# One kernel for four stacked blocks: the sparse sums run two products a step, half of the soft-MoE head moves into the recurrence

## The diff under test

The sparse sums run one half pair a step for the first 32 steps as before and then a whole pair a step (four products of 256 columns), so that they end at step 143; the two halves of one expert share a PSUM bank and experts alternate between two banks. From step 148 on the tokens 0 to 127 of each batch (their states are complete) are transposed, normalised and turned into logits inside the recurrence: VectorE takes the inverse roots by an integer guess and three Newton steps, ScalarE drains the logits to SBUF, and steps 175 to 222 carry two logit products of 512 columns each. Every step also gets one to three products of 256 columns whose result nothing reads. The soft-MoE phase keeps tokens 128 to 255 of each batch. The expert table for the biases shrinks from 128 columns per expert to one, read with stride 0. The state at the start comes from a tensor loaded in the first stage, and loads for the fourth block move to batch 2.

```diff
+def inverse_root(dve, ch, out, v, tmp):
+    ch.link(dve.tensor_scalar(out.bitcast(I32), v.bitcast(I32), -0.5, 1597463007.0, ALU.mult, ALU.add))
+    yield
+    for _ in range(3):
+        ch.link(dve.tensor_tensor(tmp, out, v, ALU.mult))
+        yield
+        ch.link(dve.scalar_tensor_tensor(tmp, tmp, -0.5, out, ALU.mult, ALU.mult))
+        yield
+        ch.link(dve.scalar_tensor_tensor(out, tmp, 1.5, out, ALU.add, ALU.mult))
+        yield
...
 # phase_gru
+    FREE = 148
+    LOGIT_AT = FREE + 27
-        h_init = sb("h_init", [P, KC, B])
-            sp.dma_start(h_init[:, :, :], A["cond_chan"].rearrange("(c p) n -> p c n", p=P)).then_inc(s["load"], 16)
...
 # GpSimd
-            for i in range(S):
-                value(i)
-                if MU_AT <= i < MU_AT + 3 * NSLOT // MU:
-                    slots(i - MU_AT)
+            for pair in range(E3 * NSC):
+                value(2 * pair)
+                value(2 * pair + 1)
...
+                if pair >= MU_FROM and pair % 2 == 0 and (pair - MU_FROM) // 2 < 3 * NSLOT // MU:
+                    slots((pair - MU_FROM) // 2)
...
 # TensorE
+            def early_tokens(d):
+                if 0 <= d < 2:
...
+                    for b in (2 * d, 2 * d + 1):
+                        for c in range(KC):
+                            p = pe.transpose(bank[SPARSE_BANK[d]][...], k.steps[:, 1:1 + P, c * B + b, 2], k.ident[:, :])
...
+                if 16 <= d < 16 + B:
...
+                    for c in range(KC):
+                        p = pe.transpose(bank[SPARSE_BANK[b % 2]][...], k.normed[:, 2 * b, c * P:(c + 1) * P], k.ident[:, :])
...
+                m = t - LOGIT_AT
+                if 0 <= m < 3 * B * 4:
...
+                    for n in (2 * third, 2 * third + 1):
+                        c, (u, v) = n // 3, PAIRS[n % 3]
+                        p = pe.matmul(bank[SPARSE_BANK[g % 2]], k.unit_parts[:, u, c, 2 * b * P:(2 * b + 1) * P], k.mu_parts[v][:, c, q * 512:(q + 1) * 512],
+                                      start=(n == 0), stop=(n == 5))
...
+            def keep_warm(t, times):
+                spare = bank[R_BANK[(t // BLK + 1) % 2]][:, D:2 * D]
+                for _ in range(times):
+                    pe.matmul(spare, w_hh[:, 0, 0, 0:P], w_hh[:, 0, 1, 0:D], start=False, stop=False, skip_group_check=True)
...
                 next(following, None)
 
-                pair, c = t // 2, t % 2
...
-                for part in range(2):
-                    p = pe.matmul(bank[SPARSE_BANK[c]][:, 0:D], k.hot[:, 0, n, c * P:(c + 1) * P], values[:, pair % RING, part, :],
-                                  start=(n == 0 and part == 0), stop=(n == NSC - 1 and part == 1))
...
+                if t < 2 * NSC:
+                    sparse(t // 2, (t % 2,))
+                elif t - NSC < E3 * NSC:
+                    sparse(t - NSC, range(KC))
+                else:
+                    early_tokens(t - FREE)
+                if 2 * NSC <= t < NSC + E3 * NSC or LOGIT_AT <= t < LOGIT_AT + 3 * B * 4:
+                    keep_warm(t, 1)
+                elif t < S - 1:
+                    keep_warm(t, 3)
...
 # ScalarE, each step, behind the tanh
+                early_tokens(t - FREE)          # copies, squares, and the drains of 128x512 logits
...
 # VectorE, each step, ahead of the wait for r
+                early_tokens(t)                 # moments, shift, norm, inverse roots, low parts, maxima of the logits
...
 # phase_moe_experts, TensorE
-                for j in range(2):
-                    for c in range(KC):
-                        t = pe.transpose(bank[b][...], k.steps[:, 1 + j * P:1 + (j + 1) * P, c * B + b, 2], k.ident[:, :])
+                for c in range(KC):
+                    t = pe.transpose(bank[STATE_BANK[b]][:, c * P:(c + 1) * P], k.steps[:, 1 + P:1 + 2 * P, c * B + b, 2], k.ident[:, :])
...
             channels(0)
-            channels(1)
-            for g in range(NL):                 # NL = 8
-                logits(0, g)
-                if g < NT - 2:
-                    channels(g + 2)
+            for q in range(NQ):                 # NQ = 4
+                logits(0, q)
+            for b in range(1, B):
+                channels(b)
...
 # in each batch: ahead(0) to ahead(7) becomes ahead(0) to ahead(3)
-                        pe.matmul(..., pick_e[r * HE:r * HE + 32 + E2, 4 * q + 2 * a + r, :], b2_parts[...],
+                        pe.matmul(..., pick_e[r * HE:r * HE + 32 + E2, 4 * q + 2 * a + r:4 * q + 2 * a + r + 1].broadcast_to([32 + E2, SL]), b2_parts[...],
...
 # phase_moe_experts, VectorE
             unit_lo(0)
...
+            for _ in inverse_root(dve, ch, rstd[:, others], var[:, others], tmp[:, others]):
+                pass
+            shifted(1)
+            drain(0, 0)
+            normed(1)
+            shifted(2)
+            drain(0, 1)
+            normed(2)
+            shifted(3)
+            drain(0, 2)
+            normed(3)
+            drain(0, 3)
             maxima(0)
+            for b in range(1, B):
+                unit_lo(b)
```

More of the change, by code:

```diff
@@ L1065, in late_tensors, with phase_gru @@
     k.mu_parts = [sb("mu_hi", [P, KC, NSLOT], F16), sb("mu_lo", [P, KC, NSLOT], F16)]
-def phase_gru(k, A):
+    k.slot_out = sb("slot_out", [P, 2, E2, D], F16)
+    k.normed = sb("normed", [P, NT, D + HE])
+    k.junk = sb("junk", [P, NT, D])
+    k.unit_parts = k.x_chan[:, :, :].rearrange("p c t -> p (c t)").bitcast(F16).rearrange("p (a c t) -> p a c t", a=2, c=KC)
+    head = k.slot_out[:, 0, 0:4, :].rearrange("p e d -> p (e d)").bitcast(F32)
+    k.gamma, k.beta = head[:, 0:D], head[:, D:2 * D]
+    k.scale2 = sb("scale2", [P, 1])
+    k.l2 = sb("l2", [P, 2, B])
+    k.chunk_top = sb("chunk_top", [P, B, 8])
+    k.even_top = sb("even_top", [P, B])
+    k.even_neg = sb("even_neg", [P, B])
+    k.even_logit = [k.steps[:, :, :, :].rearrange("p t g r -> p (t g r)")[:, 0:NSLOT], k.junk[:, :, :].rearrange("p i d -> p (i d)"),
+                    k.w_both[:, 0:NSLOT], k.mu_inv[:, :]]
+def inverse_root(dve, ch, out, v, tmp):
[8 more added lines that the diff above has]
+        yield
+def phase_gru(k, A, over):
     nc, bank = k.nc, k.bank
@@ L1091, in phase_gru @@
         w_base = sb("w_base", [P, KC, D])
+        stats = sb("stats_e", [P, B, 6])
+        mv = sb("mv_e", [P, B, 2])
+        spread = sb("spread_e", [P, B])
+        rstd = sb("rstd_e", [P, B])
+        sqsum = sb("sqsum_e", [P, B])
+        tmp = sb("tmp_e", [P, B])
+        squares = sb("squares_e", [P, D])
         s = {n: k.sem("gru_" + n) for n in
-             "hot init bias load wcat r_sum n_sum z_sum r n n_in hi state lo val pair half sparse_hi sparse_out base inv unit mu_hi mu_lo".split()}
+             "hot init bias wcat r_sum n_sum z_sum r n n_in hi state lo val pair sparse_hi sparse_out base inv unit mu_hi mu_lo ln_load beta xt xc shifted norm ut uhi ulo sq l2 log drain chain".split()}
+        nc.clear_and_free_semaphores(over)
         block = ctx.enter_context(nc.Block())
@@ L1179, in recurrent, with sparse @@
                 return pe.matmul(out, w, state, start=False, stop=last, skip_group_check=True)
+            def sparse(pair, cs):
+                e, n = pair // NSC, pair % NSC
+                pe.wait_ge(s["val"], 2 * pair + 2)
+                if e == 0 and 2 * n >= EARLY_HOT:
+                    pe.wait_ge(s["hot"], 2 * n + 2 - EARLY_HOT)
+                if n == 0 and e >= 2:
+                    pe.wait_ge(s["sparse_out"], KC * (e - 1))
+                for c in cs:
+                    for part in range(2):
+                        p = pe.matmul(bank[SPARSE_BANK[e % 2]][:, c * D:(c + 1) * D], k.hot[:, 0, n, c * P:(c + 1) * P], values[:, pair % RING, part, :],
+                                      start=(n == 0 and part == 0 and c == 0), stop=(n == NSC - 1 and part == 1), skip_group_check=True)
+                    if c == KC - 1:
+                        p.then_inc(s["pair"], 1)
@@ L1230, in sparse_out, with early_tokens @@
             def sparse_out(e, c):
[L1232 to L1236, removed]
+                act.wait_ge(s["pair"], NSC * (e + 1))
+                act.activation(k.w_cat[:, 0, c, (e + 1) * D:(e + 2) * D], bank[SPARSE_BANK[e % 2]][:, c * D:(c + 1) * D], ACT.Copy, scale=CSC / GSC).then_inc(s["sparse_hi"], 1)
+            def early_tokens(d):
+                if 0 <= d < B:
+                    act.wait_ge(s["xt"], d // 2 * 2 + 2)
+                    act.activation(k.junk[:, d, :], bank[SPARSE_BANK[d // 2]][:, d % 2 * D:(d % 2 + 1) * D], ACT.Copy).then_inc(s["xc"], 1)
+                if 16 <= d < 16 + B:
+                    b = d - 16
+                    act.wait_ge(s["ut"], b + 1)
+                    act.activation(k.unit_parts[:, 0, :, 2 * b * P:(2 * b + 1) * P], bank[SPARSE_BANK[b % 2]][:, b // 2 * D:(b // 2 + 1) * D].rearrange("p (c n) -> p c n", c=KC),
+                                   ACT.Copy).then_inc(s["uhi"], 1)
+                if 20 <= d < 20 + B:
+                    b = d - 20
```

(143 more changed lines are left out.)

254 lines of the change are left out of this document (123 added, 131 removed).

## What the kernel has to compute

```python
# third block: h = GRU(cond, x);   x = x + soft_moe(h)
def cell(h, x):
    gi = x @ W_ih + b_ih
    gh = h @ W_hh + b_hh
    r, z = sigmoid(i_r + h_r), sigmoid(i_z + h_z)
    n = tanh(i_n + r * h_n)
    return (1.0 - z) * n + z * h          # 256 steps, each needs the one before

mean, var = moments(h)                      # per token, over D
x_ln = (h - mean) / sqrt(var + 1e-5) * gamma + beta
x_n = l2norm(x_ln) * scale
logits = einsum('bnd,des->bnes', x_n, l2norm(mu, axis=0))       # 256 x 2048 per batch
dispatch = softmax(logits, over tokens); combine = softmax(logits, over the 2048 slots)
slot_in = einsum('bnd,bnes->besd', x_ln, dispatch)
slot_out = gelu(slot_in @ W1 + b1) @ W2 + b2
x = x + einsum('bsd,bns->bnd', slot_out, combine)

# fourth block: 8 experts; per expert a sum of 2048 weighted entries scattered into a 256 x 256 matrix
vals = routing @ (softmax(expert_atom_weights) @ atoms * sigmoid(importance))
contrib = segment_sum((xt[:, cols] * vals).T, rows, num_segments=256)
```

## Where the time went without the edit

| | before |
|---|---|
| time, median of three runs | 898.66 us (897.64 to 898.9) |
| profiled execution, own time | 898.18 us |
| profiled execution, span | 896.4 us |
| TensorE busy | 822.7 us (92%) |
| VectorE busy | 550.2 us (61%) |
| ScalarE busy | 384.9 us (43%) |
| GpSimd busy | 179.6 us (20%) |
| first scan of the recurrence, last scan | 180.4 us, 601.1 us |

### Profiler output for the unedited kernel

The page is one execution under the profiler, slowest core; times in us unless marked ns, Lnnn a source line. Parts: engine busy times, 40 slices in busy tenths (PEclk is TensorE's granted clock), DMA queues, the critical chain, the costliest instruction groups (busy, mean ns, idle before and its releaser), DMA issues. The chain is left out here.

```text
span 896.4 us, 31783 instructions
## 1 busy us (share of the span) xinstructions
PE 822.7 (92%) x13000; PEld 596.1 (67%) x13003; DVE 550.2 (61%) x2114; ACT 384.9 (43%) x1679; POOL 179.6 (20%) x365
## 2 busy tenths in 40 slices
PE   6677897899999999999999999986699999988998
PEld 4566544677787787778787778753266565756654
DVE  7999789655556554444444444447666657466487
ACT  5777566533333333333333333333535363544411
POOL 1000000022322226664222222237000000000100
PEclk9999799955555555555555555557799999999999
DMA  9500000000000000000000000003000001010000
GB/s 293 180 1 0 1 0 1 9 8 4 3 3 4 3 4 3 3 3 3 4 3 3 3 3 3 4 9 129 13 12 7 20 2 23 2 24 1 2 24 24
DMA packets 20684, 18.85 MB, mean 21 GB/s; under 512 B 13210, under 2 KB 18570, under 8 KB 20107
## 3 DMA queue, kind: packets, MB, share of 16 engines
q1 hardware_dynamic: 20392, 17.01, 6.2%
q10 hardware_dynamic: 162, 0.01, 0.0%
HBM read 13.87 MB, written 1.05 MB: 17 GB/s over the span
## 5 line engine op out<-in xcount | busy, mean ns | idle before, releaser
L1179 PEld LDWEIGHTS psum<-parts,w_hh_parts 128*128 128x128 f16 x8192 | 241.0, 104 | 91.7 <-DVE parts L1283 89.9
L1179 PE MATMUL psum<-parts,w_hh_parts 128*128 128x4 f16 (+1 forms) x8192 | 261.2, 168 | 4.4 <-DVE parts L1283 2.5
L1123 POOL TENSOR_SCALAR values<-hot,w_ih 128x256 f16<-128x256 f16 x256 | 122.2, 479 | 266.7 <-DVE parts L1287 217.7
L1221 PE MATMUL psum<-values,hot 128*128 128x256 f16 x512 | 170.2, 436 | 0.0
L1241 ACT ACTIVATE r_gate<-psum 128x8 f32<-128x8 f32 x256 | 46.1, 180 | 237.8 <-PE psum L1179 237.8
L1280 DVE TENSOR_TENSOR_SCAN n_in<-r_gate,psum 128x24 f32<-128x24 f32 x256 | 52.1, 204 | 125.4 <-ACT r_gate L1241 125.2
L1283 DVE TENSOR_TENSOR_SCAN parts<-k_gate,steps 128x24 f16<-128x24 f32 x256 | 54.6, 213 | 82.8 <-ACT steps L1248 82.8
L615 PE MATMUL psum<-w,w_ih_parts 128*128 128x64 f16 (+2 forms) x612 | 89.3, 306 | 0.7 <-PEq L627 0.7
L1221 PEld LDWEIGHTS psum<-values,hot 128*128 128x128 f16 x512 | 75.7, 181 | 0.0
L367 PE MATMUL psum<-hit,ones_bf 128*128 128x64 bf16 x1024 | 48.4, 199 | 18.1 <-DVE hit L482 18.0
L1246 ACT ACTIVATE k_gate<-psum 128x8 f32<-128x8 f32 x256 | 46.3, 181 | 37.5 <-PE psum L1179 0.2
(11 more groups left out here) (340 smaller groups left out, 1233.9 us busy)
## 6 DMA issues: line engine op xcount, KB each, us to landing
w<-in_w_dram SPq DMA_DIRECT2D x2, 1024.0 KB, 10.1
mu_unit<-in_mu_dram SPq DMA_DIRECT2D x1, 2048.0 KB, 16.4
bw<-in_bw_dram SPq DMA_DIRECT2D x2, 1024.0 KB, 19.0
moe_w<-in_moe_w_dram SPq DMA_DIRECT2D x2, 1024.0 KB, 6.2
x_tok<-in_x_dram SPq DMA_DIRECT2D x4, 256.0 KB, 4.1
x_chan<-in_x_chan_dram SPq DMA_DIRECT2D x1, 1024.0 KB, 8.8
mu_unit<-hot SPq DMA_TRANSPOSE x64, 2.4
out_dram<-junk SPq DMA_DIRECT2D x8, 128.0 KB, 1.7
```

What stands on the lines that cost most here:

```text
L1123: pool.tensor_scalar(values[:, pair % RING, part, :], k.hot[:, 1, n, :], gated_parts[:, part, n, e:e + 1], 0.0, ALU.mult, ALU.add).then_in ...
L1179: return pe.matmul(out, w, state, start=False, stop=last, skip_group_check=True)
L1221: p = pe.matmul(bank[SPARSE_BANK[c]][:, 0:D], k.hot[:, 0, n, c * P:(c + 1) * P], values[:, pair % RING, part, :], start=(n == 0 and part = ...
```

## A guess before measuring

The chain TensorE, ScalarE, VectorE, ScalarE, VectorE was to set the recurrence's pace, with other TensorE work hidden while it fits. The terms 8 - 3 + 15 + 1 + 13 + 1.5 gave 35 us less, about 864 us, range 846 to 886.

## Timing with the edit

New time over old: 1.0069, so slower.

| | before | changed |
|---|---|---|
| time, median | 898.69 us (897.64 to 898.9, 4 runs) | 911.97 us (899.83 to 915.84, 4 runs) |
| ratio to before | | 1.0069, 95% interval 1.0035 to 1.0102 |
| profiled execution, own time | 898.18 us | 909.29 us |
| profiled execution, span | 896.4 us | 907.6 us |
| first to last scan of the recurrence | 180.4 to 601.1 us: 420.7 | 177.0 to 640.8 us: 463.8 |

The change is slower by about 1%, where 35 us less were forecast; its quickest execution took longer than the slowest of before (899.83 against 898.9 us). The ratio leaves out the two slowest executions of the changed kernel (914.65 and 915.84 us) and so stands nearer to 1 than the two medians do. The executions of the changed kernel also differ more among themselves than those of before: their mean granted clock was 0.859 to 0.888, and the one at 0.888 was the quickest.

The account below looks back on a forecast made before the run.

Parts of the forecast that it names:

- 5 us less: Recurrence of 256 steps: about 8 us gained by the chain, less 3 us for transposes put into a few steps.
- The new steps keep it streaming more than before, so I expect full clock: Recurrence: the added products keep TensorE streaming, so its clock is full; it stayed at 1.00 early in the kernel.
- five products, with the recurrent weight loads and the preparation, just fit into a step at full clock: Recurrence step: products 0.55 us, recurrent weight loads 0.93 and preparation some 0.1 make 1.58 us, within the step.
- The gain of the chain at full clock: Recurrence: only the spacing of 16 tiny products shrinks, about 8 us less over 256 steps.
- three more products at half clock cost 0.64 us a step: Recurrence at half clock: three more products add 0.64 us of work a step, of which about 0.44 us would show.
- The prediction's own rival: Half clock through the recurrence: 256 steps at 0.44 us add 113 us, time near 984 us; chance of slower 0.14.
- The head, 15 us less: After the recurrence: one tile needed first and four logit chunks, 13 to 14 us, so 15 us less.
- The batches behind it, with the exponential, 14 us less: Three later batches lose half their logit products, 13 us less; an exponential moved ahead of the wait, 1 us less.
- The load at the start, 1.5 us less: Start: it no longer waits for a small load, 1.5 us less.
- 3 us for the transposes in the recurrence: Recurrence: transposes put into a few steps cost 3 us.

## Review

### Why the prediction was wrong

It forecast 35 us less and the kernel became slower (911.97 us against 898.69, ratio 1.0069). All of the miss lies in the recurrence of 256 steps, which was to take 5 us less and takes 43.1 us more (463.8 us against 420.7 from the first scan to the last). The changed kernel adds products to each step whose result nothing reads, which were to keep TensorE at full clock there; the clock did not stay full.

The main cause is GpSimd. The change makes it scale two operands a step instead of one (0.94 us instead of 0.48), so that its 48 operations on the slot vectors (bringing them to unit length and splitting them into two float16 parts), 0.40 to 0.73 us each, start later in the step. They then lie under the VectorE scan that reads two SBUF operands and that TensorE waits for; that scan took up to 0.71 us instead of 0.21 and ended when GpSimd did. TensorE's weight loads waited 0.67 us for it instead of 0.16, and the granted clock, which had been 1.00 since the recurrence began, fell to 0.50 at 268 us and came back only for a while at a time. At half clock a step with five products' worth of work takes 2.24 us instead of 1.59. With the slot operations cut to 8 of 128 columns (ScalarE copied the other columns unnormalised in steps 0 to 31), the clock was 1.00 throughout steps 41 to 135, they took 151.5 us instead of 189.4, and the kernel took 873.29 us, ratio to before 0.9737. That shows that the slot operations are the cause. The doubled pace is what makes them collide: in the kernel before with three unread products added to each step, the same slot operations behind one scaling a step held the scan for 0.05 us, the clock stayed at 1.00 there, and the kernel took 892.96 us, ratio to before 0.9947. That it is the waiting TensorE that brings the clock down is argued, from the order in the trace and from the first of these edits, and not shown by itself. What exactly makes the clock fall in one such step and not in another was not separated, and the executions of the kernel differ in it (899.83 to 915.84 us).

A second and smaller cause: in steps from 148 on that carry no logits the change has three unread products, and the clock fell there, at 462.7 and 589.0 us. With the small slot operations in place, five instead of three there made steps 148 to 222 take 122.1 us instead of 128.5 and the kernel 866.03 us instead of 873.29. With both edits the recurrence took 415.1 us, 5.6 us less than before the change, close to the 5 us less that had been forecast for it.

The Trainium skill, "TensorE: Matmul & The Clock Gate", Part 1, says that the clock has two states, 1.2 and 2.4 GHz, and that it is activity that releases the slower one. The trace agrees on the states (0.50 and 1.00 and nothing between) and on the direction: the kernel before ran its recurrence at 0.50, and with three more products a step at 1.00 for all but 21 us of it. The Trainium skill, "GPSIMD Engine Reference", Specifications, says that GpSimd shares its SBUF interfaces with VectorE and contends with VectorE instructions that have two SBUF inputs. The trace agrees: 0.71 us against 0.21 for the scan with two SBUF operands, and 0.20 us, untouched, for the scan with one SBUF and one PSUM operand under a GpSimd operation of 0.67 us in the kernel before.

Point by point:

- "The new steps keep it streaming more than before, so I expect full clock" is the step that failed. The full clock held in 145 of the 255 steps between the scans, steps 0 to 53 among them; 110 ran wholly or partly at half clock. It took the clock of a step from TensorE's own work alone, and never asked what GpSimd's doubled work would do to the scan that starts TensorE. The prediction priced no GpSimd work at all, though the page of before had it (0.48 us a scaling, 256 times). Its ground was thin as well: of its two rows one had TensorE busy 13.95 of 20 us at 1.00 and the other 99.88 of 100 us at 0.50, so the busy share did not order the clock. That more products can lift it was right, as the kernel before with three more showed.
- That five products, with the recurrent weight loads and the preparation, just fit into a step at full clock (a sum of 1.58 us): right that they fit. The nearness to the measured 1.588 us is luck, since steps with three products took the same 1.588 us: it is the length of the chain, and the weight loads still waited 0.16 us for VectorE with five. The gain of the chain at full clock, put at 8 us over 256 steps, was 45 ns a step, which would be 11.5 us over all 256.
- That three more products at half clock cost 0.64 us a step, of which 0.44 us would show: the mechanism was right, the term mis-sized. It was 0.61 us (2.240 against 1.633), over a third more, so TensorE had less slack in the step than was counted.
- The prediction's own rival was a half clock through all 256 steps, at 984 us. It came for part of them: 209 of 464 us of the recurrence.
- The head, 15 us less: 15.2 (28.2 us to 13.0). The batches behind it, with the exponential, 14 us less: 12.7. The load at the start, 1.5 us less: 1.6 from the first preparatory products of the phase to the first recurrent one (2.52 us to 0.90); the stage in front of it also ended 1.75 us earlier, which the change does not explain.
- 3 us for the transposes in the recurrence: with five unread products in steps 148 to 174 these ran at full clock and took 44.7 us against 42.9 for 27 ordinary ones, 1.8 us.

### What to carry to other kernels

When an engine off the critical path gets twice the work per step, lay its operations on the timeline of one step and look at which instruction of the critical engines they will now lie under; its busy share (20% here) says nothing on that. Work that is meant to hold TensorE's clock must be judged in every kind of step of a loop, by a profile of each: here the clock fell in steps with three unread products, mostly held with five, and fell in the steps in which GpSimd held up VectorE. Filler work that fits only at full clock makes a fall of the clock dearer: the step went from 1.59 to 2.24 us, where the lighter step of before lost 0.045 us.

### What the runs showed of the hardware

- A VectorE scan of 24 columns with two SBUF operands that started 0.08 us after a GpSimd operation of 0.73 us ended 0.06 us after it: it waited for the whole operation and did not merely slow down. The same held behind operations of 0.40 and 0.67 us, where the scan took 0.36 and 0.66 us and also ended 0.06 us after them.
- For 32 products of 4 columns with their weight loads the clock hardly matters: 0.97 us at full clock, 1.01 to 1.04 at half.
- The clock is not set by unread work alone: without any, it rose for 17 and 7 us in steps with four sparse products and for 68 us in the steps with logit products of 512 columns (a mean of 0.82 in 500 to 560 us), and with five a step it still fell once the preparatory products ended.
